# A mixture-of-experts macaron layer: every second slot's rows transposed by the loading DMA, lent weights stored in 22 transfers, and the order of the work at the attention's end

## The diff under test

From the ninth slot of each feed-forward on, the odd-numbered slots (71 of 158) are loaded by two transfers: one that transposes the [128 x 512] fp16 part on its way into the same buffer, and one with the 16 words of goals of each row. TensorE's four transposes and ScalarE's copy are left out for these slots, and up() reads the buffer itself. Buffers of such slots come free with up instead of with the transposes; the counts of semaphores and the choice of PSUM banks follow. The lent weights are stored in 22 transfers (512 KB and 256 KB), one in every second slot, in place of 33 of 256 KB, one in every slot. At the attention's end the gates, the choice and the mask of batch B - 2 move ahead into the loop's last round, the mask is made by a reduction of its own ahead of the rank's other steps, gate divisions move behind other work, and the slot table is made ahead of the last gate division.

```diff
@@ -181,6 +181,7 @@
...
             rows = whole[:, :, 0:H].bitcast(f16)
+            rowsT = rows.rearrange("p c (q n) -> p c q n", q=4)
             goal = tile("goal", [P, NG, 1], u32)
@@ -230,6 +231,21 @@
...
 
+            def by_load(n):
+                return n % SLOTS >= NX and n % 2 == 1
+
+            def turned_upto(n):
+                return sum(not by_load(i) for i in range(n + 1))
+
+            def loads_upto(n):
+                return sum(32 if by_load(i) else 16 for i in range(n % NX, n + 1, NX))
+
+            def turned_slot(t):
+                return [i for i in range(2 * SLOTS) if not by_load(i)][t - 1]
+
+            def side_bank(s):
+                return (turned_upto(s + 1) - 1) % 2
+
             def by_act(n):
@@ -257,12 +273,19 @@
...
                     c = n % NX
+                    if n >= NX and by_load(n - NX):
+                        sp.wait_ge(each("up"), n - NX + 1)
+                    elif n >= NX:
+                        sp.wait_ge(each("turned"), turned_upto(n - NX))
                     if n >= NX:
-                        sp.wait_ge(each("turned"), n - NX + 1)
                         sp.wait_ge(each("goal"), n - NX + 1)
...
                         sp.wait_ge(padded[n // 4], 64)
-                    sp.dma_start(whole[:, c, :], x_rows[m][bass.ds(row0, P), :]).then_inc(loaded[c], 16)
+                    if by_load(n):
+                        sp.dma_start_transpose(rowsT[:, c], x_rows[m][bass.ds(row0, P), 0:H].bitcast(f16)).then_inc(loaded[c], 16)
+                        sp.dma_start(whole[:, c, H:], x_rows[m][bass.ds(row0, P), H:]).then_inc(loaded[c], 16)
+                    else:
+                        sp.dma_start(whole[:, c, :], x_rows[m][bass.ds(row0, P), :]).then_inc(loaded[c], 16)
 
@@ -306,13 +329,11 @@
...
                         sp.wait_ge(ev("lo_split"), E)
-                    if m == 0 and 14 <= n < 14 + 3 * (E - LENT):
-                        j = (n - 14) // 3
-                        for half in range(2):
-                            if (n - 14) % 3 == half:
-                                some = slice(half * HC * INNER * 2, (half + 1) * HC * INNER * 2)
-                                sp.dma_start(w1_lent[:, j, some], lent1[:, j, some]).then_inc(ev("lent_stored"), 16)
-                        if (n - 14) % 3 == 2:
+                    if m == 0 and 14 <= n < 14 + 4 * (E - LENT) and n % 2 == 0:
+                        j = (n - 14) // 4
+                        if (n - 14) % 4 == 0:
+                            sp.dma_start(w1_lent[:, j], lent1[:, j]).then_inc(ev("lent_stored"), 16)
+                        else:
                             sp.dma_start(w2_lent[:, j], lent2[:, j]).then_inc(ev("lent_stored"), 16)
@@ -324,7 +345,7 @@
...
                 if m == 0:
-                    sp.wait_ge(ev("lent_stored"), 48 * (E - LENT))
+                    sp.wait_ge(ev("lent_stored"), 32 * (E - LENT))
                 if m == 1:
@@ -374,7 +395,7 @@
...
                     e = pool.value_load(slot_tab[0:1, 1, n - FIRST:n - FIRST + 1], min_val=0, max_val=E - 1)
-                    pool.wait_ge(loaded[c], 16 * (n // NX) + 16)
+                    pool.wait_ge(loaded[c], loads_upto(n))
                     if n >= NG:
@@ -430,16 +451,17 @@
...
                 def turn_rows(n):
-                    c = n % NX
-                    pe.wait_ge(loaded[c], 16 * (n // NX) + 16)
-                    if n >= 2:
-                        pe.wait_ge(each("rT"), n - 1)
-                    if gates_at(n - 3) is not None:
-                        pe.wait_ge(each("byT"), m * B + gates_at(n - 3) + 1)
-                    if bias_at(n - 3) is not None:
-                        pe.wait_ge(each("residual"), m * NT + bias_at(n - 3) + 1)
+                    c, t = n % NX, turned_upto(n)
+                    pe.wait_ge(loaded[c], loads_upto(n))
+                    if t > 2:
+                        pe.wait_ge(each("rT"), t - 2)
+                        for at in range(max(FIRST, turned_slot(t - 2) - 1), turned_slot(t - 1) - 1):
+                            if gates_at(at) is not None:
+                                pe.wait_ge(each("byT"), m * B + gates_at(at) + 1)
+                            if bias_at(at) is not None:
+                                pe.wait_ge(each("residual"), m * NT + bias_at(at) + 1)
                     for q in range(4):
-                        mm = pe.transpose(bank16[n % 2][:, q * P:(q + 1) * P], rows[:, c, q * P:(q + 1) * P],
+                        mm = pe.transpose(bank16[(t - 1) % 2][:, q * P:(q + 1) * P], rows[:, c, q * P:(q + 1) * P],
                                           ident16[:, :])
@@ -447,14 +469,19 @@
...
                 def up(n, e):
-                    pe.wait_ge(each("rT"), n + 1)
+                    if by_load(n):
+                        pe.wait_ge(loaded[n % NX], loads_upto(n))
+                        left = rowsT[:, n % NX]
+                    else:
+                        pe.wait_ge(each("rT"), turned_upto(n))
+                        left = rT[:, (turned_upto(n) - 1) % 2]
                     pe.wait_ge(each("up_bias"), n + 1)
...
                         for r, w in PRODUCTS:
-                            mm = pe.matmul(o, rT[:, n % 2, 2 * r + k, :], w1s[:, bass.ds(e, 1), k, w, :], start=False,
+                            mm = pe.matmul(o, left[:, 2 * r + k, :], w1s[:, bass.ds(e, 1), k, w, :], start=False,
                                            stop=(k == HC - 1 and w == 1), skip_group_check=True)
@@ -479,17 +506,19 @@
...
                 def turn_gates(s, g):
-                    pe.wait_ge(each("rT"), s + 2)
+                    pe.wait_ge(each("rT"), turned_upto(s + 1))
                     pe.wait_ge(each("by_expert"), m + 1)
+                    if g:
+                        pe.wait_ge(each("residual"), m * NT + g * TPB)
                     for t in range(TPB):
-                        mm = pe.transpose(bank16[(s + 1) % 2][0:PARTS, t * P:(t + 1) * P], by_expert[:, g * TPB + t, :],
+                        mm = pe.transpose(bank16[side_bank(s)][0:PARTS, t * P:(t + 1) * P], by_expert[:, g * TPB + t, :],
                                           ident16[:, :])
...
                 def bias_product(s, i):
-                    pe.wait_ge(each("rT"), s + 2)
+                    pe.wait_ge(each("rT"), turned_upto(s + 1))
                     pe.wait_ge(each("byT"), m * B + i // TPB + 1)
-                    pe.matmul(bank[(s + 1) % 2][:, 0:H], byT[0:PARTS, i // TPB % 2, i % TPB * P:(i % TPB + 1) * P],
+                    pe.matmul(bank[side_bank(s)][:, 0:H], byT[0:PARTS, i // TPB % 2, i % TPB * P:(i % TPB + 1) * P],
                               b2_parts[0:PARTS, :], start=True, stop=True).then_inc(each("bias_made"), 1)
@@ -527,7 +556,7 @@
...
                         bias_product(s, bias_at(s))
-                    if s + 2 < LAST:
+                    if s + 2 < LAST and not by_load(s + 2):
                         turn_rows(s + 2)
@@ -541,10 +570,11 @@
...
                 def rows_out(n):
-                    act.wait_ge(each("turned"), n + 1)
-                    if n >= 2:
-                        act.wait_ge(each("up"), n - 1)
-                    act.activation(rT[:, n % 2], bank16[n % 2][:, 0:512].rearrange("p (q n) -> p q n", q=4),
+                    t = turned_upto(n)
+                    act.wait_ge(each("turned"), t)
+                    if t > 2:
+                        act.wait_ge(each("up"), turned_slot(t - 2) + 1)
+                    act.activation(rT[:, (t - 1) % 2], bank16[(t - 1) % 2][:, 0:512].rearrange("p (q n) -> p q n", q=4),
                                    ACT.Copy).then_inc(each("rT"), 1)
@@ -585,7 +615,7 @@
...
                         act.wait_ge(each("bias_made"), m * NT + (g - 1) * TPB)
-                    act.activation(byT[0:PARTS, g % 2, :], bank16[(s + 1) % 2][0:PARTS, 0:512], ACT.Copy).then_inc(each("byT"), 1)
+                    act.activation(byT[0:PARTS, g % 2, :], bank16[side_bank(s)][0:PARTS, 0:512], ACT.Copy).then_inc(each("byT"), 1)
 
@@ -634,7 +664,8 @@
...
                     if s + 2 < LAST:
-                        rows_out(s + 2)
+                        if not by_load(s + 2):
+                            rows_out(s + 2)
                         up_bias_in(s + 2, held[s + 2])
@@ -836,7 +867,7 @@
...
                     dve.wait_ge(each("bias_made"), m * NT + i + 1)
-                    dve.scalar_tensor_tensor(X[:, i, :], X[:, i, :], grow[:, i:i + 1], bank[(s + 1) % 2][:, 0:H], ALU.mult,
+                    dve.scalar_tensor_tensor(X[:, i, :], X[:, i, :], grow[:, i:i + 1], bank[side_bank(s)][:, 0:H], ALU.mult,
                                              ALU.add).then_inc(each("residual"), 1)
@@ -1045,9 +1076,12 @@
...
             def u_turn(n, k):
-                pair = {(3, 2): 0, (3, 5): 1}.get((n % 4, k))
+                pair = {(3, 2): 0, (3, 3 if n == NU - 1 else 5): 1}.get((n % 4, k))
                 b = n // 4 - 1
```

(60 more changed lines are left out.)

## The program it belongs to

```
def ffn(x):                       # norm_w, gate_w, gate_b, w1, b1, w2, b2
    t = xf * rsqrt(mean(xf * xf) + EPS) * norm_w
    vals, idx = top_k(t @ gate_w.T + gate_b, 4)        # 16 experts
    G = zeros.at[tokens, idx].set(softmax(vals))
    h = einsum('mh,eoh->emo', t, w1) + b1              # 512 wide
    a = minimum(h[..., ::2], 7); b = clip(h[..., 1::2], -7, 7)
    y = einsum('emi,edi->emd', a * sigmoid(1.702 * a) * (b + 1), w2) + b2
    return x + einsum('me,emd->md', G, y)

x = x + 0.5 * ffn(layernorm(x))
x = x + attention(layernorm(x))   # 16 heads of 16, ALiBi bias, causal
x = x + 0.5 * ffn(layernorm(x))
```

## Where the time went without the edit

| | |
|---|---|
| time, median of 3 runs | 904.75 us (904.38 to 905.96) |
| the profiled execution: time, span | 903.41 us, 901.7 us |
| TensorE, VectorE, ScalarE, GpSimd busy | 662.5, 647.4, 515.4, 357.6 us |
| 150 us of the second feed-forward's slots (700 to 850): slots begun | 62 |
| in the same stretch, ScalarE's copy of the transposed rows (L547) | 594 ns each, 36.8 us |
| in the same stretch, VectorE's six operations of a slot (L788, L796, L803, L810, L817 and L839) | 424, 425, 425, 419, 414 (41 of 61 slots) and 471 ns (16 of 61) |
| row loads of the whole program (SyncE's queue) | 158 of 136 KB |
| last batch: row_to (L1873), gate division (L1880 to L1883), pad_at (L1889) start at | 640.18, 640.82 to 641.44, 641.86 us |

### One profiled run, no edit

How to read it: one execution, slowest core, us unless ns; L and a number is a source line. 1 busy time by engine, 2 the same in 40 slices (tenths; PEclk the granted TensorE clock), 3 DMA queues, 4 the chain that set the end, 5 groups by cost and what they waited for, 6 DMA issues and landing times.

```text
span 901.7 us, 22495 instructions
## 1 busy us (share of the span) xinstructions
PE 662.5 (73%) x5472; PEld 397.0 (44%) x5472; DVE 647.4 (72%) x2084; ACT 515.4 (57%) x1043; POOL 357.6 (40%) x513
## 2 busy tenths in 40 slices
PE   2222079999999917778898898886249999999920
PEld 2222046666666603223343353444126666666610
DVE  5888347777877765688687778648318888787757
ACT  2644058878888724257645636451048888888800
POOL 2777734444445414201200223335525444445420
PEclk9999999999999957899998999997569999999965
DMA  9866576666534363622301315439453333333158
GB/s 300 334 240 233 187 244 207 207 212 207 163 104 143 74 198 100 226 86 73 102 21 37 96 58 174 146 111 370 174 166 102 110 107 110 110 106 112 52 170 296
DMA packets 98930, 141.24 MB, mean 157 GB/s; under 512 B 16860, under 2 KB 78805, under 8 KB 98680
## 3 DMA queue, kind: packets, MB, share of 16 engines
q1 hardware_dynamic: 80472, 100.72, 35.2%
q0 software_dynamic: 13728, 34.64, 10.8%
q10 hardware_dynamic: 4608, 4.46, 1.4%
HBM read 79.13 MB, written 64.24 MB: 159 GB/s over the span
## 4 chain that ended last, share of the span: by engine, by line
PE 60%; DVE 12%; issue 9%; POOL 7%; ACT 5%; DMA 4%; ACTq 2%; SPq 0%; DVEq 0%; POOLq 0%
PE banks L457 23%; PE banks L477 11%; POOL x_rows L370 6%; PE banks L442 4%; PE banks L466 4%; ACT w2s L1574 3%; PE banks L1417 3%; PE banks L1375 2%; PE banks L1305 2%; PE banks L1351 2%; DVE pbh L1737 2%; DVE X L851 2%; PE banks L1328 2%; DVE X L1679 2%; DMA arena<-y_rows 1%
## 5 line engine op out<-in xcount | busy, mean ns | idle before, releaser
L390 POOL DMA_INDIRECT y_rows<-y,goal x158 | 156.1, 988 | 208.8 <-DVE y L817 107.5
L457 PE MATMUL banks<-w1s,rT 128*128 x948 | 234.0, 384 | 0.4 <-ACT rT L547 0.4
L1737 DVE CUSTOM_DVE_ANT_0 pbh<-banks,maskq 128x128 bf16<-128x128 f32 (+3 forms) x256 | 113.2, 487 | 40.7 <-PE banks L1328 33.1
L1574 ACT ACTIVATE w2s<-banks 128x1024 f32<-128x1024 f32 (+3 forms) x128 | 89.7, 701 | 88.5 <-PE banks L1359 86.1
L788 DVE TENSOR_SCALAR pbh<-banks 128x256 f32<-128x256 f32 x158 | 67.0, 424 | 93.9 <-ACT pbh L554 91.2
L477 PE MATMUL banks<-w2s,hsT 128*128 x948 | 129.5, 273 | 3.1 <-DVE hsT L810 3.1
L457 PEld LDWEIGHTS banks<-w1s,rT 128*128 128x128 f16 x948 | 86.7, 99 | 77.6 <-issue 4.5
L581 ACT ACTIVATE banks<-arena 128x512 f32 x158 | 95.0, 602 | 38.8 <-issue 24.7
L547 ACT ACTIVATE rT<-banks 128x512 f16<-128x512 f16 x158 | 93.7, 594 | 5.5 <-PE banks L442 4.5
L1267 POOL DMA_INDIRECT x_rows<-row,row_to x64 | 62.3, 974 | 85.6 <-PE banks L1359 49.5
L477 PEld LDWEIGHTS banks<-w2s,hsT 128*128 128x128 f16 x948 | 85.3, 98 | 12.4 <-issue 3.8
(11 more groups left out here) (251 smaller groups left out, 1057.9 us busy)
## 6 DMA issues: line engine op xcount, KB each, us to landing
row<-x_rows SPq DMA_DIRECT2D x158, 136.0 KB
arena<-in_w SPq DMA_DIRECT2D x16, 512.0 KB, 6.3
w1s<-y_rows SPq DMA_DIRECT2D x16, 512.0 KB, 5.0
arena<-y_rows SPq DMA_DIRECT2D x16, 512.0 KB, 8.0
arena<-b_rows SPq DMA_DIRECT2D x10, 768.0 KB, 10.7
qk_split<-w1s SPq DMA_DIRECT2D x48, 128.0 KB
arena<-qk_split SPq DMA_DIRECT2D x64, 96.0 KB, 2.5
w_lent<-w1s SPq DMA_DIRECT2D x22, 256.0 KB
```

The lines of the kernel that those rows point to most:

```text
L390: pool.indirect_dma_start(y_rows[m], bass.IndirectOffsetOnAxis(ap=goal[:, n % NG, :], axis=0), y[:, n % NY, :], None, bounds_check=K * T - ...
L457: mm = pe.matmul(o, rT[:, n % 2, 2 * r + k, :], w1s[:, bass.ds(e, 1), k, w, :], start=False, stop=(k == HC - 1 and w == 1), skip_group_che ...
L1574: act.activation(probs[j][:, 2 * pl:2 * pl + 2, :], banks[:, 2:4, 0:SEQ - j * P], ACT.Exp, scale=0.25).then_inc(s("exp"), 1)
L1737: dve.tensor_tensor_reduce(junk[:, (n * U + j) % 3, 0:W], query_bank[(n * U + j) % 3][:, 0:W], maskq[:, SEQ - W:], 1.0, -3e38, ALU.add, AL ...
```

## Timing with the edit

Faster: a run takes 1.7% less time than it did.

The kernel takes 889.97 us (median of 4 runs, 886.97 to 891.19) against 904.79 us before (median of 4): ratio 0.983, 95% interval 0.9813 to 0.9847, or 14.8 us less. The profiled execution after took 889.28 us, its span is 887.6 us.

The account below looks back on a forecast made before the run. The prediction took TensorE to bound the slots. It summed 13.4 us from the slots and 3.7 us from the attention's end to 17.1 us, giving 887.7 us, stated as 888 us, 80% range 881 to 906.

Parts of the forecast that it names:

- the slot term: Feed-forward slots: 71 slots without row transposes save 0.21 us each, 14.9 us, less 1.5 us, leaving 13.4 us.
- The 1.5 us: Feed-forward slots: taken off the 14.9 us for slots in which VectorE is late, at about 2.1 us against 2.29 us.
- The transposing load: Row loads: no profile row; DMA share could reach 0.98 in the first feed-forward, 0.72 in the second; estimated 0.5 us for 128 KB.
- The way to a slower kernel: Slot pairs: a transposing load makes a pair 5.3 us instead of 4.8, giving 936 us; chance of slower 0.20.
- the 2.5 us: Attention's end: gain counted, of 4.05 us, for moving batch B - 2's choice and mask into the loop's last round.
- the 1.2 us for the mask and the division: Attention's end: gain from making the mask first and the last gate division after pad_at, about 1.2 us.
- the term for the attention's end: Attention's end: 3.7 us gained in all from the moved choice and mask, the earlier mask and the later gate division.

## Afterwards

### Why the prediction was right on the loads and wrong on the attention's end

**The main cause.** The kernel is 14.8 us faster (904.79 to 889.97 us, ratio 0.983) because TensorE, which is busy for 44.75 to 45.00 us of every 45 in the slots, no longer does the four row transposes in 71 of 158 slots. Each such slot step fell from 2.40 to 2.17 us, by 0.22 us when read to the nanosecond (2.397 and 2.174). With the transposing loads alone the kernel took 889.79 us, the full gain. With four transposes of the identity, read by nobody, put back on TensorE in those slots it took 904.02 us, as the kernel before (904.90 us beside it), although ScalarE still had its copies less. The prediction said this and sized a step at 0.21 us from the last slots of the profile before.

**The size of the slot term.** Predicted were 71 steps of 0.21 us, 14.9 us, less 1.5 us, which makes 13.4 us. The two slot stages of the full change became 7.2 us shorter each, 14.4 us, and with the loads alone 8.0 and 7.2 us. The 1.5 us were taken off for slots in which VectorE would be late, as its work was put at 2.1 us a slot against a new mean of 2.29 us. That step failed. The 2.1 us are the sum of durations as shown, and these overlap: VectorE's operations are shown as 0.42 us long but start as little as 0.34 us apart. From the profile before, three starts of VectorE and the busy times of the 150 us with 62 slots (PE, PEld, VectorE third):

```profile
760.50 0.42 DVE L796 SCALAR_TENSOR_TENSOR pbh<-pbh 128x256 f32<-128x256 f32 x1
760.85 0.42 DVE L810 COPY hsT<-banks 128x512 f16<-128x512 f16 x1
761.19 0.47 DVE L839 SCALAR_TENSOR_TENSOR X<-X,grow,banks 128x256 f32<-128x256 f32 x1
```

```profile
700.00:850.00 150.00, 150.00 (x1261) 101.93 (x1260) 118.74 (x303) 124.55 (x272) 71.89 (x122) 1.00 0.35 105
```

That is 118.74 us for 62 slots, 1.9 us each, and in the full change VectorE is busy for 37.4 us of 45. The profile shows one wait of TensorE's matmuls for it in the slots of the full change, 0.7 us in the second step of the second feed-forward, before the first slot with a transposing load; in the kernel before that wait was 0.4 us.

What was lost against 71 x 0.223 = 15.8 us, 1.4 us, was in single steps. In the second feed-forward, with 0.8 us of it, the second step took 2.92 us for 2.57, and those around the gate transposes 0.1 to 0.2 us more each. The near agreement of 13.4 with 14.4 us is thus in part chance: a step was sized 0.01 us too low, and a discount for a loss that did not come stood near one of the same size that did.

**The transposing load.** The prediction had no row for it and allowed for a share of the DMA engines of 0.98 in the first feed-forward and 0.72 in the second. They became 0.75 and 0.44. The packets of the row loads between 690 and 830 us, from the trace's DMA records (size in bytes, count, mean ns):

```
before   1088 B  x7313   63 ns
after    1088 B  x3824   66 ns
after     256 B  x15360  20 ns
after      64 B  x3840   10 ns
```

A plain load is 128 packets of 1088 bytes, 128 x 66 ns / 16 = 0.53 us of all 16 engines; a transposed one is 512 packets of 256 bytes, 512 x 20.4 / 16 = 0.65 us, and 0.08 us for the goals. So it costs 0.2 us more of engines that were idle for more than half of the time in the second feed-forward and for more than a third in the first, where the prediction had allowed 1.7 us (0.36 of 4.8). By the Trainium skill, page "DMA: Bandwidth & Descriptors", section "Latency and other measured facts", such a transfer with a non-contiguous middle dimension ran at 261 GB/s, an estimated 0.50 us for 128 KB; the trace's 0.65 us is 30% above it, and the conclusion is the same. The way to a slower kernel, a pair of slots bound by its transposing load, was far off: of 4.6 us for a pair the engines were busy for 0.44 x 4.6 = 2.0 us, 0.73 us of it for the transposed load, which would have had to take more than four times as long.

**The attention's end.** Here the prediction failed. It counted 2.5 us for moving the choice and mask of batch B - 2 into the loop's last round, and 1.2 us for the earlier mask and the later gate division. With the new end alone the kernel took 904.43 us against 905.77 us, ratio 0.9992 (0.9978 to 1.0007): at most 2.0 us and perhaps nothing. With the choice put back behind the loop in the full change the stretch from the last maximum to the first row load was 82.3 us for 82.1: the 2.5 us are not there. The step that failed is that the choice could begin earlier. VectorE waits in front of it for TensorE's gate product in either order, and its logits start 28.1 us after the last maximum with the choice in the loop, 27.8 us with it put back and 28.3 us in the kernel before. Why TensorE's product comes no sooner with the earlier order the runs do not separate, as its granted clock differed there as well.

Of the 1.2 us for the mask and the division 0.9 us are there up to pad_at (from the last batch's logits to pad_at 5.93 us for 6.86), but only 0.1 us up to row_to (5.07 us for 5.18). And part of pad_at's gain was lost because two chains of about 20 us end almost together: the padding stores on ScalarE's queue, which hang on pad_at, and 16 scatters on GpSimd, which hang on row_to. In the kernel before the padding stores ended last, 0.4 us behind the scatters. With the new end alone pad_at came 3.6 us earlier and row_to 2.8 us, and the scatters ended last, 0.8 us behind the stores. The prediction followed the one chain that the profile showed and did not ask which came next.

How much of the 3.6 and 2.8 us is the new order stays open. TensorE's granted clock was full in the stretch from 35 to 38 us after the last maximum with the new end alone, and at its lower level (0.51) in the full change, and the stretch from the last maximum to the first row load took 80.6 us there and 82.1 us here (83.7 before). In all, the prediction counted 13.4 + 3.7 = 17.1 us and 14.8 were measured: the slot term was 1.0 us too small and the term for the attention's end at least 1.7 us too large.

**The stores.** The prediction gave the change from 33 stores of the lent weights to 22 no term. With the 22 stores alone the kernel took 906.38 us against 905.77 us, ratio 1.0011 (1.0000 to 1.0021). Stores and end together, without the transposing loads, took 906.5 us against 904.9 us, ratio 1.0020 (1.0006 to 1.0034). By the single ratios the two would make 1.0003 together; the difference lies within the three intervals together, and how much of it is real stays open. Fewer stores bought nothing: with the transposing loads and the old 33 stores the first slot stage took 183.5 us, with the 22 stores 184.2.

### What to carry to other kernels

Where one engine is busy without a gap, price what leaves it by the distance of two starts in the timeline, with and without the work, and take no discount for other engines unless a row shows them late. Durations in a timeline overlap, so an engine's load is its busy time divided by the slots, not the sum of its operations: here 1.9 us and not 2.1. A transpose on the way in costs a few tenths of a microsecond of DMA engines for 128 KB, and is a bargain where TensorE binds and the DMA engines have room. Before a gain is booked on a chain that hands over to another stage, look for the next chain that ends at the same place: here it ended 0.4 us earlier. And before work is moved ahead, look at what it waits for where it stands.

### What the runs showed of the hardware that was not expected

Four transposes are shown as 0.39 us in the timeline but lengthen a TensorE step by 0.22 us, since they overlap with their neighbours; 0.06 us for each, where the trace shows 219 ns for a single one. The Trainium skill, page "TensorE: Matmul & The Clock Gate", section "Part 4: PE-mode transpose", gives about 275 ns for one in a kernel. Taken as TensorE's time, it would make 71 x 4 of them an estimated 78 us; 14 to 15 us were measured, so here the measured distance of starts decides.

SyncE's queue spends 1.22 us on each transposing load (median of five) against 0.34 us for a plain one, and 0.42 us more on the small load of the goals beside it:

```profile
L285 SPq DMA_TRANSPOSE row<-x_rows x5: 1217/1218/1228, 700.1 to 718.7; - x5
```

Together with the plain load of the next slot that is 2.0 us of the 4.6 us of a pair of slots, and TensorE's matmuls on the loaded buffers waited for nothing.

TensorE's clock at the start of the attention differed from profile to profile. Windows of the kernel before (first two rows) and of the stores and the new end without the loads (last row), at the same distance from the last up:

```profile
321.30:331.30 10.00, 0.00 (x0) 0.00 (x0) 6.39 (x15) 0.00 (x0) 0.00 (x0) 0.50 0.72 234
...
351.30:361.30 10.00, 6.96 (x35) 4.16 (x35) 2.14 (x4) 4.49 (x9) 6.79 (x10) 0.83 0.52 156
```

```profile
352.30:362.30 10.00, 6.98 (x26) 4.11 (x27) 2.14 (x4) 3.23 (x6) 6.79 (x10) 0.52 0.51 158
```

Where TensorE had been idle the granted clock is 0.50, its lower level of 1.2 GHz. From 40 to 50 us after the last up it is 0.83 in one kernel and 0.52 in the other, with the same code there. The delay of the first maximum goes with it: in the four profiles with 0.83 in this window the first maximum comes 50.3 to 50.8 us after the last up, in the one with 0.66 after 51.8 us, and in the three with 0.50 to 0.52 after 52.0 to 53.4 us. Executions of one kernel differ likewise: of the twelve with the new end alone the two fastest took 901.94 and 901.99 us at a mean granted clock of 0.926 and 0.930, the two slowest 907.36 and 907.48 us at 0.917 and 0.916. What decides between them the runs do not show; it makes changes of one microsecond in this kernel hard to time.
